# The last group's denominators spread by TensorE, and no barrier before the output projections

**Profile.** The page is one execution under the profiler, slowest core; times in us unless marked ns, Lnnn a source line. Parts: engine busy times, 40 slices in busy tenths (PEclk is TensorE's granted clock), DMA queues, the critical chain, the costliest instruction groups (busy, mean ns, idle before and its releaser), DMA issues. The chain is left out here.

```text
span 2864.8 us, 48046 instructions
## 1 busy us (share of the span) xinstructions
PE 2236.1 (78%) x18931; PEld 993.3 (35%) x19034; DVE 1711.2 (60%) x3243; ACT 1381.5 (48%) x2896; POOL 309.2 (11%) x371
## 2 busy tenths in 40 slices
PE   5784898879886599868343454999999999958998
PEld 2551454435352232233222321222222222215775
DVE  4431766465763777614999427888888888522111
ACT  3351655445553366633000031677777777753333
POOL 2011321030302022310000001000011101100000
PEclk8896999989998699988555576999999999988999
DMA  3332000000001411110000003000001000001000
GB/s 103 92 74 79 1 1 1 1 30 1 1 1 63 122 24 39 35 54 1 3 3 3 3 8 111 1 13 27 4 26 28 27 18 12 32 16 60 1 1 15
DMA packets 42540, 81.25 MB, mean 28 GB/s; under 512 B 13011, under 2 KB 16380, under 8 KB 41164
## 3 DMA queue, kind: packets, MB, share of 16 engines
q1 hardware_dynamic: 42316, 78.18, 9.3%
HBM read 56.66 MB, written 20.45 MB: 27 GB/s over the span
## 5 line engine op out<-in xcount | busy, mean ns | idle before, releaser
L1238 ACT ACTIVATE arena<-psum 128x512 f32<-128x512 f32 (+2 forms) x1472 | 759.5, 584 | 299.7 <-PE psum L756 203.2
L1542 DVE TENSOR_REDUCE m_part<-psum 128x2 f32<-128x1024 f32 (+1 forms) x640 | 743.7, 1204 | 123.4 <-PE psum L723 107.1
L756 PE MATMUL psum<-arena 128*128 128x512 bf16 (+5 forms) x1593 | 447.0, 348 | 31.7 <-DMA arena<-arena 11.8
L785 PE MATMUL psum<-arena 128*32 128x512 f32 (+5 forms) x3392 | 378.7, 530 | 20.3 <-ACT arena L1238 8.4
L723 PE MATMUL psum<-arena 24*128 24x512 bf16 (+5 forms) x1664 | 292.5, 367 | 72.3 <-DVE m_part L1542 33.3
L756 PEld LDWEIGHTS psum<-arena 128*128 128x128 bf16 x1696 | 131.0, 97 | 438.7 <-ACT arena L1238 297.5
L1003 PE MATMUL psum<-arena 64*32 64x32 bf16 x6144 | 63.1, 190 | 177.1 <-issue 102.9
L723 PEld LDWEIGHTS psum<-arena 24*128 24x128 bf16 (+1 forms) x1664 | 72.4, 93 | 290.9 <-issue 150.2
L1984 POOL TENSOR_TENSOR arena<-arena 128x512 f32<-128x512 f32 x64 | 112.9, 1764 | 419.6 <-DVE arena L1659 419.6
L1083 PEld LDWEIGHTS psum<-arena 128*128 128x128 f32 x1024 | 134.7, 192 | 60.8 <-issue 60.3
L1441 ACT ACTIVATE arena<-psum,arena 128x512 f32<-128x512 f32 x128 | 87.9, 687 | 139.1 <-PE psum L1074 139.0
(11 more groups left out here) (252 smaller groups left out, 3110.8 us busy)
## 6 DMA issues: line engine op xcount, KB each, us to landing
parts<-arena SPq DMA_DIRECT2D x72, 256.0 KB, 3.5
arena<-dens SPq DMA_DIRECT2D x32, 512.0 KB
arena<-parts SPq DMA_DIRECT2D x64, 192.0 KB, 5.9
arena<-parts SPq DMA_DIRECT2D x64, 96.0 KB
arena<-in_f_w SPq DMA_DIRECT2D x2, 2048.0 KB
arena<-arena SPq DMA_DIRECT2D x128, 4.0 KB
arena<-in_f_tab SPq DMA_DIRECT2D x1, 2048.0 KB
arena<-in_f_qk SPq DMA_DIRECT2D x2, 1024.0 KB
```

The source lines that it names most:

```text
L756: mm = pe.matmul(dst[:, at:at + q1 - q0], keys_of(r, True, slot, c, slice(kt * P, (kt + 1) * P)), B.Q[a.key_rows(r, True), slot, c, base + ...
L785: mm = pe.matmul(dst[r, q0:q1], B.V[:, b, g, kt, r], p, start=first and k == 0, stop=last and k == len(segs) - 1, skip_group_check=True)
L1238: act.activation(B.PT[:, n % 8, 0:cols], bank[a.logit_banks[n % len(a.logit_banks)]][:, 0:cols], ACT.Exp, scale=a.scale) \
L1542: dve.tensor_reduce(row[:, h0:h1 + 1:h1 - h0], score_ring[r % 2].rearrange("p (r x) -> p r x", r=2)[:, :, 0:x1 - x0], AX_X, ALU.max).then_ ...
```

**Timings so far.**

| what | value |
|---|---|
| time, median of 3 runs (lowest, highest) | 2866.27 us (2861.91, 2867.52) |
| profiled execution: its own time, span | 2866.72 us, 2864.8 us |
| TensorE, VectorE, ScalarE, GpSimd busy | 78%, 60%, 48%, 11% |
| A0: last weighing ends, projections start, end | 209.8, 241.0, 257.5 us |
| A1: the same | 1240.8, 1255.7, 1271.8 us |
| A3: last exponential's copy ends, `post` starts, stage ends | 2531.0, 2555.0, 2588.6 us |
| A3: weighings of the eight steps; granted TensorE clock there, in tenths of full speed | 1795.1 to 2531.0 us; 9 in every slice |

**Computes.**

```python
# layer 0: 16 heads of 8, causal, window of 64; layer 1: 16 heads of 8, causal
attn = softmax(q @ k.T * 8 ** -0.5, masked)
s = (attn @ v).merge_heads() @ wo (+ bo)
# layer 3: differential attention, 16 heads with two halves of 4, v of 8, no mask
a1, a2 = softmax(q1 @ k1.T * 0.5) @ v, softmax(q2 @ k2.T * 0.5) @ v
o = a1 - lam * a2
o = o * rsqrt(mean(o ** 2, -1) + 1e-5) * w * (1 - 0.2)
s = o.merge_heads() @ w_proj.T + b_proj
```

**Change tried.** For the last step (7) alone, the gather, inversion, write, read-back and `even` are dropped. Instead, one matmul per half and per block of 512 tokens with a constant 128x128 matrix (`denrow`, one more constant that is loaded at the start) copies row 8 of each head to its 32 rows in PSUM; ScalarE takes 1/d as exp(-ln d) into `B.PT`; and VectorE multiplies. Steps 0 to 6 keep the chain. The barrier between the attention and `post` is dropped in all three; `post` waits instead for the counted events, block by block: blocks 0 and 1 for steps 0 to 3, blocks 2 and 3 for step 6 and the tail. In A3, ScalarE's first logarithm of the root mean square waits for the whole tail, as both use `B.PT`.

```diff
@@ -81,6 +81,7 @@
         self.invert_at = {(i + 1, at): k for k, i in enumerate(last) if i + 1 < len(self.items)}
         self.even_at = {(i + 2, 14): k for k, i in enumerate(last) if i + 2 < len(self.items)} if sieve else {}
         self.per_even = 4 if halves == 2 else 1
+        self.ends = [(h, qb) for qb in range(2) for h in range(halves)]
         lead = 14 if halves == 2 else 6 if window else 12
         self.uses = [(0, k) for k in range(self.ring)]
         for i in range(1, len(self.items)):
...
@@ -418,8 +419,8 @@
 
         def post_events(a):
             m = 16 * (a.halves == 2)
-            d = 16 * a.halves * a.steps
-            return Events("post_", den=d, out_den=d, back=d, inv=a.halves * a.steps, norm=a.per_even * a.steps, ms=m, log=m, rstd=m, on=m,
+            d = 16 * a.halves * (a.steps - 1)
+            return Events("post_", tail=len(a.ends), tail_log=len(a.ends), tail_inv=len(a.ends), last=2 * a.per_even, den=d, out_den=d, back=d, inv=a.halves * (a.steps - 1), norm=a.per_even * (a.steps - 1), ms=m, log=m, rstd=m, on=m,
                           out=BLOCKS, s=BLOCKS)
 
         PREP, ATT, POST = {}, {}, {}
@@ -566,6 +567,8 @@
                     if done is not None:
                         spread_out(done)
                 for i, s in a.after_rows.items():
+                    if s == a.steps - 1:
+                        continue
                     if i >= len(a.items):
                         gather(s)
                     if i + 1 >= len(a.items):
@@ -816,8 +819,16 @@
                         mm = pe.matmul(bank[2 + n % 2], wo[:, g, :], B.o[:, 0, g, blk(n)], start=(g == 0), stop=(g == 3))
                     mm.then_inc(e["out"].sem, 1)
 
+                for k, (h, qb) in enumerate(a.ends):
+                    pe.wait_ge(*ATT[a.name]["taken"](a.fills * len(a.items)))
+                    if k >= 2:
+                        pe.wait_ge(*e["tail_log"](k - 1))
+                    pe.matmul(bank[k % 2], R["denrow"][:, :], B.o[:, h, 3, SEQ + qb * BL:SEQ + (qb + 1) * BL], start=True, stop=True) \
+                      .then_inc(e["tail"].sem, 1)
                 for n in range(BLOCKS):
-                    pe.wait_ge(*e["norm"](a.per_even * 4 * (n // SB + 1)))
+                    pe.wait_ge(*e["norm"](a.per_even * (4 if n < SB else a.steps - 1)))
+                    if n >= SB:
+                        pe.wait_ge(*e["last"](a.per_even * (n - SB + 1)))
                     if a.halves == 2:
                         for g in range(4):
                             k = 4 * n + g
@@ -858,7 +869,6 @@
             projections(PREP["a0"], R["a0_qk"], 4)
             barrier(pe, "a0_prep")
             tiled(A0, ATT["a0"], B0, xnT, P, R["a0_wv"])
-            barrier(pe, "a0")
             post(A0, POST["a0"], B0, R["a0_wo"])
             barrier(pe, "a0_post")
 
...
@@ -1251,10 +1259,17 @@
                     else:
                         act.activation(sT[:, blk(n)], bank[2 + n % 2], ACT.Identity, bias=bias).then_inc(e["s"].sem, 1)
 
+                for k in range(len(a.ends)):
+                    act.wait_ge(*e["tail"](k + 1))
+                    act.activation(B.PT[:, k, :], bank[k % 2], ACT.Ln).then_inc(e["tail_log"].sem, 1)
+                    act.wait_ge(*e["tail_log"](k + 1))
+                    act.activation(B.PT[:, k, :], B.PT[:, k, :], ACT.Exp, scale=-1.0).then_inc(e["tail_inv"].sem, 1)
                 for n in range(BLOCKS):
                     if a.halves == 2:
                         for g in range(4):
                             k = 4 * n + g
+                            if k == 0:
+                                act.wait_ge(*e["last"](2 * a.per_even))
                             act.wait_ge(*e["ms"](k + 1))
                             if k >= 8:
                                 act.wait_ge(*e["on"](k - 7))
...
@@ -1579,11 +1591,23 @@
                         invert(a.invert_at[i, k])
                     if (i, k) in a.even_at:
                         even(dve, a, B, a.even_at[i, k])
-                for s in range(a.steps):
+                for s in range(a.steps - 1):
                     if s >= len(a.invert_at):
                         invert(s)
-                    if s >= len(a.even_at) if a.sieve else s == a.steps - 1:
+                    if a.sieve and s >= len(a.even_at):
                         even(dve, a, B, s)
+                for k, (h, qb) in enumerate(a.ends):
+                    t = slice(SEQ + qb * BL, SEQ + (qb + 1) * BL)
+                    dve.wait_ge(*po["tail_inv"](k + 1))
+                    if h == 0:
+                        dve.tensor_tensor(B.o[:, 0, 3, t], B.o[:, 0, 3, t], B.PT[:, k, :], ALU.mult).then_inc(po["last"].sem, 1)
+                    else:
+                        dve.scalar_tensor_tensor(out=B.o[:, 1, 3, t], in0=B.o[:, 1, 3, t], scalar=small[:, 7:8], in1=B.PT[:, k, :],
+                                                 op0=ALU.mult, op1=ALU.mult).then_inc(po["last"].sem, 1)
+                        dve.wait_ge(*po["last"](4 * qb + 2))
+                        dve.tensor_tensor(B.o[:, 0, 3, t], B.o[:, 0, 3, t], B.o[:, 1, 3, t], ALU.add).then_inc(po["last"].sem, 1)
+                        dve.wait_ge(*po["last"](4 * qb + 3))
+                        dve.tensor_tensor(B.o[:, 1, 3, t], B.o[:, 0, 3, t], B.o[:, 0, 3, t], ALU.mult).then_inc(po["last"].sem, 1)
 
             def post(a, e, B, vec=None):
                 if a.halves == 2:
...
@@ -2031,6 +2052,9 @@
     b8 = np.zeros((32, 32), f)
     b8[:8] = 0.125
     w["blk32"] = np.kron(np.eye(4), b8).astype(f)
+    den = np.zeros((32, 32), f)
+    den[8] = 1
+    w["denrow"] = np.kron(np.eye(4), den).astype(f)
     part = half_swap(512, 64)
     for l in range(DEPTH):
         m = x["L0_ffn_wqkv"][l]
```

More of the change, by code:

```diff
@@ L167 @@
 UNITS = 2 * QT
-STAGES = ["load", "ln0", "a0_prep", "a0", "a0_post"]
+STAGES = ["load", "ln0", "a0_prep", "a0_post"]
 for _l in range(DEPTH):
@@ L172 @@
     STAGES += [f"f0_mlp{_l}"]
-STAGES += ["gate0", "ln1", "a1_prep", "a1", "a1_post", "f1", "gate1", "ln2", "f2", "gate2",
-           "ln3", "a3_prep", "a3", "a3_post", "f3", "gate3", "store"]
+STAGES += ["gate0", "ln1", "a1_prep", "a1_post", "f1", "gate1", "ln2", "f2", "gate2",
+           "ln3", "a3_prep", "a3_post", "f3", "gate3", "store"]
 COMPUTE = 3
@@ L212, in load @@
             groups[group] = names
-        load("consts", "ident", "identb", "masks", "blk64", "blk32", "iota", "iota_kk", "iota_ri")
+        load("consts", "ident", "identb", "masks", "blk64", "blk32", "denrow", "iota", "iota_kk", "iota_ri")
         for name in groups["consts"]:
@@ L938, in _ @@
             tiled(A1, ATT["a1"], B1, ckv, 33, R["a1_wv"])
-            barrier(pe, "a1")
             post(A1, POST["a1"], B1, R["a1_wo"])
@@ L1058, in _ @@
             tiled(A3, ATT["a3"], B3, xnT, P, R["a3_wv"])
-            barrier(pe, "a3")
             post(A3, POST["a3"], B3, R["a3_wo"])
@@ L1283, in _ @@
             tiled(A0, ATT["a0"], B0)
-            barrier(act, "a0")
             post(A0, POST["a0"], B0)
@@ L1340, in _ @@
             tiled(A1, ATT["a1"], B1)
-            barrier(act, "a1")
             post(A1, POST["a1"], B1, bias=R["a1_b"][:, 4:5])
@@ L1423, in _ @@
             tiled(A3, ATT["a3"], B3)
-            barrier(act, "a3")
             post(A3, POST["a3"], B3, bias=R["a3_vec"][:, 1:2])
@@ L1631, in _ @@
             tiled(A0, ATT["a0"], B0)
-            barrier(dve, "a0")
             post(A0, POST["a0"], B0)
@@ L1724, in _ @@
             tiled(A1, ATT["a1"], B1)
-            barrier(dve, "a1")
             post(A1, POST["a1"], B1)
@@ L1886, in _ @@
             tiled(A3, ATT["a3"], B3)
-            barrier(dve, "a3")
             post(A3, POST["a3"], B3, vec=small[:, 8:9])
```

**Predicted.** It took the wait for the last step's denominators in the transfer chain to bound three attention ends. Gains of 16.2, 14.8 and about 18 us sum to 49, less about half a microsecond for the constant: 2818 us, within 2809 to 2826.

**After the run.** New time over old: 0.9826, so faster.

The changed kernel takes 2814.93 us, the median of four runs (2806.74 to 2815.74), against 2864.28 us for the kernel before (four runs too, 2861.91 to 2867.52). The ratio is 0.9826, with a 95% interval from 0.9805 to 0.9846: 49 us less.

A forecast was written before the change was run, and what follows sets the result against it.

The forecast's parts named there:

- What bounded the ends: Ends of A0, A1, A3: engines wait for the last denominators' transfers, 31.3, 14.9 and 26.2 us, all on the path.
- A0, a gain of 16.2 us: End of A0: only blocks 2 and 3 remain after step 6, 9.7 us; the end moves from 257.5 to 241.3 us.
- A1, a gain of 14.8 us: End of A1: all four blocks follow two tail matmuls, about 14 us; they end near 1257 instead of 1271.8 us.
- A3, a gain of about 18 us: End of A3: ScalarE starts the root mean squares near 2539.6 instead of 2557.2 us; with TensorE warmer, about 18.
- The added constant, half a microsecond: At the start: loading one more constant may delay it, taking about half a microsecond off the gain.
- The clock, as the way to a slower kernel: Through A3: TensorE granted a tenth less clock, giving about 2891 us; slower had a chance of 0.02.
- The three large terms: Gains at the ends of A0, A1 and A3: 16.2, 14.8 and about 18 us, 49 us in sum.

**Why the prediction was right.**

The prediction was 2818 us, within 2809 to 2826 us, and the kernel takes 2814.93 us, from 2864.28. The main cause of the gain is that the output projections of the attentions of layers 0, 1 and 3 (A0, A1, A3) no longer wait for the last step's denominators to go through the transfer chain (gather, inversion, write, read-back): the three attention ends, each from the attention's last copy to the last projected block, got 50.8 us shorter in the first profile and 49.6 us in a second one, against 49.4 us between the medians. With all those transfers still made, but the projections no longer waiting for them, the kernel took 2812.54 us.

- **What bounded the ends.** It was said that nothing computes there and that all of the wait is on the path. With the new way to spread the denominators alone (a matmul, a logarithm and an exponential), and the barriers ahead of the projections back in place, the kernel took 2821.58 us, 41.2 us less than the 2862.80 us of before in those runs. With the barriers removed alone, and the chain kept, it took 2848.03 us, 14.8 us less. Both together gave 47.0 us less. Removing the barriers is thus worth 5.8 us on top of the shorter tail, though 14.8 us alone: without them half of the projections run under the chain, and that saves little once the chain's last step is gone. The 5.8 us lie in A1 and A3, whose ends are 4.4 and 2.7 us longer with the barriers.
- **A0, a gain of 16.2 us.** Measured: 17.7 and 17.0 us. As said, the denominators of step 6, the last one that still goes through the chain, became the next limit; TensorE waits 10.6 us for them in the changed kernel. The excess over 16.2 us was not forecast: in the first profile step 6 was normalised 19.5 us behind the attention instead of the 21.2 us of before, and in the second TensorE took 8.7 us for the two blocks behind it instead of the forecast 9.7. What the prediction didn't separate is the barrier's part: that blocks 0 and 1 (the first half of the tokens) run before step 6 arrives doesn't need its removal, for with the barrier in place TensorE starts them after 9.5 us of waiting and the stretch is 28.8 us, against 30.0 and 30.7 us without it.
- **A1, a gain of 14.8 us.** Measured: 14.7 and 14.6 us. All four blocks run in 13.90 us, at the pace that had been read from A3's projections of before (8 records in 3.59 us).
- **A3, a gain of about 18 us.** Measured: 18.4 and 18.0 us. The sum of one matmul, four pairs of logarithm and exponential, and VectorE's last three operations had put ScalarE's first root mean square 8.6 us behind the attention, and it came 8.6 us behind it. That the sum fits to a tenth is partly luck, as two of its terms missed in opposite ways: the four pairs took 4.7 us, not 5.4, and from their end to the root mean square it was 2.7 us, not 2.1, since VectorE, still at the first block, took up the second one 1.0 us after it was ready.
- **The added constant, half a microsecond.** This is the one term that did not show. The A0 attention ends at 210.4 us in the profile of before and at 208.3 and 209.6 us in those of the change, so the start was not delayed by more than it varies from run to run.
- **The clock, as the way to a slower kernel.** Through A3's attention the granted clock is 0.97 of full speed in both kernels, so this didn't occur.

The three large terms were 49 us in the prediction and 50.8 and 49.6 us in the profiles. Of the 3 us between the predicted and the measured time, 2 are the starting point: the prediction subtracts from 2866.27 us, the median of the first three runs, and with a fourth it is 2864.28. The rest is within what the runs of one kernel differ by: the changed kernel's go from 2806.74 to 2818.62 us.

**What to carry to other kernels.**

Where a pipeline's last element goes through a path made for throughput, its latency stands bare at the end: read how long the chain is from the last producer to the first consumer, and give the last element a short path of its own, even one that costs engine work (here 4 to 8 matmul records, 4 to 8 ScalarE operations and 2 to 8 of VectorE's in place of gather, inversion, write, read-back and multiply). A transfer chain that runs beside the work cost nothing measurable here (2812.54 us with it, 2815.77 without); where the projections waited for the same chain, each of the three ends was 10 to 19 us longer than with the short path, the barriers being in place in both. And two changes that take the same wait off the path don't add: time each alone before crediting either, and look for the element that stands next in the line, as step 6 does in A0. Most of what is left of that wait is the read-back: 7.6 us from its issue (217.84 us) to GpSimd's multiply, with the 16 DMA engines busy for 0.22 of the time on average (219.5 to 225 us). Whether a read-back spread otherwise would be shorter, no run here tested.

**What the runs showed of the hardware.**

A short pause can cost TensorE more than its length. With the short path for the denominators but the barriers back, TensorE paused 2.4 us in A1 and then took 15.70 us for the 32 projection records that took 13.90 us without the pause; the table by stretches of that kernel shows the granted clock at the full 2.4 GHz during the pause and at 0.63 of it, on average, in the first 4.7 us after the restart:

```profile
1221.91:1224.33 2.42, 0.01 (x1) 0.00 (x0) 1.39 (x2) 1.57 (x3) 0.00 (x0) 1.00 0.00 0
1224.33:1229.00 4.67, 4.67 (x7) 2.03 (x8) 0.00 (x0) 0.00 (x0) 0.00 (x0) 0.63 0.00 0
1229.00:1240.03 11.03, 11.03 (x26) 4.53 (x24) 0.00 (x0) 2.06 (x3) 0.00 (x0) 1.00 0.00 0
```

In A0 of the changed kernel, after 10.6 us of waiting, the clock is at 0.50 (1.2 GHz) for the first 4.7 us, and 16 records take 9.83 us instead of 7.03. The Trainium skill, "TensorE: Matmul & The Clock Gate", section "What's actually happening", calls the throttled state the default one, which activity releases; the two levels and the order of these rows agree with that.

Not every pause is followed by the lower level. In A3 the changed kernel pauses TensorE for 3.44 us ahead of the root mean squares (2497.73 to 2501.17 us), and in its first profile the granted clock stays at 1.00:

```profile
2496.00:2501.17 5.17, 1.73 (x6) 0.42 (x4) 4.26 (x7) 2.41 (x5) 0.00 (x0) 1.00 0.00 0
2501.17:2508.30 7.13, 6.53 (x12) 1.97 (x13) 4.06 (x6) 6.97 (x12) 0.00 (x0) 1.00 0.00 0
```

In the second profile of the same kernel a pause of 3.44 us at the same place was followed by 0.77 over the next 3.2 us. So one profile doesn't tell what a pause of this length costs.

VectorE's tail multiply over 128x512 took 0.69 us each in A1 and A3, where GpSimd does nothing, but the two in A0 took 2.89 us together, the first alone 2.29, while GpSimd ran its 128x1024 multiply (215.39 to 217.73 us) beside the first. In the kernel with the barriers back the two took 2.86 us, again beside one of GpSimd's. The Trainium skill, "SBUF — State Buffer", section "Who interferes with whom", says that a VectorE instruction with two inputs in SBUF contends with a GpSimd instruction that reads SBUF, and that the one which comes second is held up; these rows agree with it. It cost nothing here, as TensorE waited for step 6 in any case.
